# Layer 2's masked attention: the subtraction of the row maxima moves from GpSimd to VectorE

## The chip, the core and the metric

The kernel runs on one core of a Trainium2 chip. The metric is the device time of one execution in microseconds. Three executions of the kernel before took 4709.07, 4711.57 and 4712.26 us, the median being 4711.57. Four engines compute: TensorE (PE in the rows, its weight loads PEld), VectorE (DVE), ScalarE (ACT) and GpSimd (POOL). SyncE (SP) issues DMAs. Each engine works through its own list of instructions in order, and they wait for each other on semaphores.

## What is computed

A stack of four layers over x of 64 batch entries x 128 tokens x 128 features. Each layer is a cross attention over a context of 77 tokens and a feed-forward part (experts, or in layer 2 a self attention). The part that matters is layer 2's cross attention: 16 heads of 8 features, whose scores get a large negative number where the mask is 1, and then a softmax over the 77 keys:

```python
h = layernorm(x)
q, k, v = heads(h @ WqT + bq), heads(ctx @ WkT + bk), heads(ctx @ WvT + bv)
scores = q @ k.T / sqrt(8) + mask * -1e9      # 64 x 16 x 128 x 77
p = softmax(scores)                           # exp(scores - max) / sum
x = x + merge(p @ v) @ WoT + bo
```

## The kernel before, in words

The layers run one after the other. `attention_layer` builds four of the eight stages: layer 1's cross attention (no mask), layer 2's (mask), layer 2's self attention, and layer 3's (top 64 of the keys). An item is one batch entry. x stays in SBUF, and each stage passes over the 64 items in a software pipeline: each engine has a function `step(s, ...)` that lists what it does in step s, for item s and for its neighbours, and `run_slots` runs it, the first and last steps written out and the rest in a loop of four steps a turn.

For item s with a mask, in the order of the data:

- TensorE `scores(s)` (line 311, eight matmuls) writes the scores of four groups of four heads into PSUM banks 0 to 3.
- VectorE `subtract_max(s, half)`, once for each half of 8 heads: line 651 adds the mask times -1e9 to the scores and writes them to T in SBUF (two instructions of 128x308), which frees the PSUM banks; line 658 takes each head's maximum (128x616 to 128x8).
- GpSimd `less_maxima(s, half)` (line 559) subtracts the maxima from T in place, 128x616, and signals `T0` or `T1`.
- One step later, TensorE `turn_scores` (line 366) transposes T head by head, in four groups of four heads; ScalarE takes the exponential (line 474) and TensorE multiplies with V (`weigh_values`, line 381).
- Two steps later ScalarE copies the product (448), TensorE turns it back (`turn_back`, line 390), and VectorE's `norm_heads` divides by the sum (lines 622 and 627) into O, which TensorE transposes (line 396) and ScalarE copies (503).
- Three steps later TensorE multiplies with Wo (`project_out`, line 404), and VectorE's `residual` adds the result to x (723) and takes statistics (725). The output bias was added to x before that, by GpSimd (541), which waits only for the normalised y (line 599).

VectorE's order in one step: `residual(s-3)`, `subtract_max(s, 0)`, `norm_heads(s-2)`, `subtract_max(s, 1)`, `normalise(s+2)` (line 599), `place_v(s+1)` (714), `spread_k(s+1)` (705). TensorE's: 404, 311, 321, four transposes of each of two groups (366), 337 and 338, 390, the other two groups (366), 396, 350, 381. TensorE's line 404 in step s waits for K of item s (line 705), since they share a PSUM bank, and line 311 needs that K too. T, mx and the other tiles have two buffers, by the item's parity.

Of the kernel before, what the change touches and what calls it, by code (L numbers as in the profile page):

```python
# [9 lines left out]
ALU = mybir.AluOpType  # L10
# [19 lines left out]
def real(i, n=B):  # L30

    return not isinstance(i, int) or 0 <= i < n


def past(i, back):

    return not isinstance(i, int) or i >= back
# [12 lines left out]
def run_slots(eng, step, lead, tail, n=B, slots=2):  # L50


    first = 4
    last = first + (n - max(lead, 2) - first) // slots * slots
    for s in range(-lead, first):
        step(s, s % slots, s // 2)
    with eng.Fori(0, (last - first) // slots) as j:
        h = eng.snap(j * (slots // 2) + first // 2)
        s0 = eng.snap(2 * h)
        for v in range(slots):  # L60
            step(s0 + v, v, h + v // 2 if v > 1 else h)
    for s in range(last, n + tail):
        step(s, s % slots, s // 2)
# [23 lines left out]
def bcast(ap, axis, n):  # L87

    a = ap.unsqueeze(axis)
    shape = list(a.shape)  # L90
    shape[axis] = n
    return a.broadcast_to(shape)
# [30 lines left out]
def norm_gpsimd_rest(pool, m):  # L123

    pool.tensor_tensor(m.RSTD[:, FIRST:B], m.norm_tmp[:, 0, FIRST:B], m.MINUS_HALF[:, FIRST:B], ALU.pow) \
        .then_inc(m.s_norm_b, 1)
# [11 lines left out]
def attention_layer(nc, m, k, w, heads, keys, scale, context=None, mask=None, topk=0, lowrank=False,  # L138
# [24 lines left out]
    q = m.at  # L163
    with ExitStack() as ctx:
        def sb(name, shape, dt=F32):
            return ctx.enter_context(nc.sbuf_tensor(f"a{k}_{name}", shape, dt))
# [14 lines left out]
        mx = sb("mx", [S, 2, heads])  # L181
        T = sb("T", [S, 2, heads * keys])
# [35 lines left out]
        with nc.Block() as block:  # L218
            nload = [0]

            @block.sync
            def _(sp):
                def load(dst, src):
                    sp.dma_start(dst, src).then_inc(m.s_weights, 16)
                    nload[0] += 1
                if lowrank:
                    for n in range(4):
                        load(U[:, n, :], w.U[n])
                        load(V[:, n, :], w.V[n])
                else:  # L230
                    load(Wq[:, :], w.Wq)
                    load(Wk[:, :], w.Wk)
                    load(Wv[:, :], w.Wv)
                    load(Wo[:, :], w.Wo)
                load(bq[:, :], w.bq.unsqueeze(1))
                load(bk[:, :], w.bk.unsqueeze(1))
                load(bv[:, :], w.bv.partition_broadcast(D))
                load(bo[:, :], w.bo.partition_broadcast(D))
                if inner is not None:
                    load(nw[:, :], w.nw.unsqueeze(1))  # L240
                    load(nb[:, :], w.nb.unsqueeze(1))
# [290 lines left out]
        @block.gpsimd  # L532
        def _(pool):
            norm_gpsimd_rest(pool, m)


            def add_bias(i, u):
                pool.wait_ge(q["y"], q.nth("y", i))
                xi = m.X[:, bass.ds(i, 1), :].rearrange("p a d -> p (a d)")
                if inner is None:  # L540
                    pool.tensor_tensor(xi, xi, bo[:, :], ALU.add).then_inc(q["bias"], 1)
                else:
                    pool.tensor_tensor(y0[:, u, :], y0[:, u, :], bo[:, :], ALU.add).then_inc(q["y0"], 1)
                    pool.wait_ge(q["y0"], q.nth("y0", i))
                    pool.tensor_tensor(xi, xi, y0[:, u, :], ALU.add).then_inc(q["bias"], 1)

            def distances(i, u, half):

                t3 = T[:, u, :].rearrange("p (k h c) -> p k h c", k=2, c=keys)[:, half, :, :]
                m3 = mx[:, u, :].rearrange("p (k h) -> p k h", k=2)[:, half, :]  # L550
                pool.wait_ge(q[f"mx{half}"], q.nth(f"mx{half}", i))
                pool.tensor_tensor(t3, bcast(m3, 2, keys), t3, ALU.subtract).then_inc(q[f"distance{half}"], 1)  # L552

            def less_maxima(i, u, half):

                t3 = T[:, u, :].rearrange("p (k h c) -> p k h c", k=2, c=keys)[:, half, :, :]
                m3 = mx[:, u, :].rearrange("p (k h) -> p k h", k=2)[:, half, :]
                pool.wait_ge(q[f"mx{half}"], q.nth(f"mx{half}", i))
                pool.tensor_tensor(t3, t3, bcast(m3, 2, keys), ALU.subtract).then_inc(q[f"T{half}"], 1)  # L559

            def step(s, v, h):
                u, a = v % 2, (v + 1) % 2
                if inner is not None and real(s + 1):
                    pool.wait_ge(q["yT"], q.nth("yT", s + 1))
                    if past(s + 1, 2):
                        pool.wait_ge(q["proj"], q.nth("proj", s + 1, 2))

                    pool.tensor_tensor(yT[:, a, :], xw[:, a, :], m.WIDTH_FEATURES[:, :], ALU.mult) \
                        .then_inc(q["xT"], 1)
                if real(s):  # L570
                    if mask is not None:
                        for half in range(2):
                            less_maxima(s, u, half)
                    if topk:
                        for half in range(2):
                            distances(s, u, half)
                    add_bias(s, u)
                if inner is not None and real(s + 2):
                    pool.wait_ge(q["ivar"], q.nth("ivar", s + 2))
                    pool.tensor_tensor(in_rstd[:, u, :], in_var[:, u, :], m.MINUS_HALF[:, 0:1], ALU.pow) \  # L580
                        .then_inc(q["irstd"], 1)
            run_slots(pool, step, 2, 0, slots=slots)

        @block.vector
        def _(dve):
# [44 lines left out]
            def subtract_max(i, u, h, half):  # L630

                banks = slice(2 * half, 2 * half + 2)
                raw = PS[:, banks, 0:hpg * keys].rearrange("p g (a c) -> p g a c", c=keys)
                t4 = T[:, u, :].rearrange("p (g a c) -> p g a c", a=hpg, c=keys)[:, banks, :, :]
                t3 = T[:, u, :].rearrange("p (k h c) -> p k h c", k=2, c=keys)[:, half, :, :]
                m4 = mx[:, u, :].rearrange("p (g a) -> p g a", a=hpg)[:, banks, :]
                m3 = mx[:, u, :].rearrange("p (k h) -> p k h", k=2)[:, half, :]
                if topk:
                    dve.wait_ge(q[f"copied{half}"], q.nth(f"copied{half}", i))
                    if past(i, 2):  # L640
                        dve.wait_ge(q[f"distance{half}"], q.nth(f"distance{half}", i, 2))
                    dve.tensor_reduce(m3, t3, AX, ALU.max).then_inc(q[f"mx{half}"], 1)  # L642
                    return
                dve.wait_ge(q["scores"], q.nth("scores", i))
                if past(i, 2):
                    turned = f"PT{turns // 2 * (half + 1) - 1}"
                    dve.wait_ge(q[turned], q.nth(turned, i, 2))
                if mask is not None:
                    dve.wait_ge(q[f"mask{u}"], h * 16 + (16 + mask_base))
                    for g in range(2):  # L650
                        last = dve.scalar_tensor_tensor(
                            out=t4[:, g, :, :], in0=bcast(mk[:, u, :], 1, hpg), scalar=-1.0e9,
                            in1=raw[:, g, :, :], op0=ALU.mult, op1=ALU.add)
                    last.then_inc(q[f"sfree{half}"], 1)
                    dve.wait_ge(q[f"sfree{half}"], q.nth(f"sfree{half}", i))
                    if past(i, 2):
                        dve.wait_ge(q[f"T{half}"], q.nth(f"T{half}", i, 2))
                    dve.tensor_reduce(m3, t3, AX, ALU.max).then_inc(q[f"mx{half}"], 1)  # L658
                    return
                dve.tensor_reduce(m4, raw, AX, ALU.max).then_inc(q[f"mx{half}"], 1)  # L660
                dve.wait_ge(q[f"mx{half}"], q.nth(f"mx{half}", i))
                dve.tensor_tensor(t4, raw, bcast(m4, 3, keys), ALU.subtract).then_inc(q[f"sfree{half}"], 1)
# [1810 lines left out]
```

## Time and profile before

| what | value |
| --- | --- |
| median of three executions | 4711.57 us |
| the profiled execution, its own time | 4709.07 us |
| its span in the profile | 4707.3 us |
| TensorE matmuls in flight | 3198.3 us (68%) |
| VectorE busy | 3460.5 us (74%) |
| ScalarE busy | 2187.9 us (46%) |
| GpSimd busy | 1542.8 us (33%) |
| L559 on GpSimd, 128 instructions | 157.7 us, 1232 ns each |
| L658 on VectorE, 128 instructions | 101.8 us, 795 ns each |
| stage of the change | about 2130 to 2540 us |

A row of the trace names the line of the kernel (L559), the engine, the operation and the tiles written and read (out<-in). The granted clock is TensorE's, as a share of 2.4 GHz; the two levels are 1.2 and 2.4 GHz, so 0.5 and 1.0. Durations of one instruction can overlap the next one's start by some tenths of a microsecond, so distances are better taken from start to start.

### The profile page before, as it was taken

How to read it: one execution, taken by the hardware profiler on the slowest of the kernel's cores; microseconds unless marked ns; L12 is line 12 of the kernel's file. 1: busy time of each engine (PE TensorE's matmuls, PEld its weight loads, DVE VectorE, ACT ScalarE, POOL GpSimd, SP SyncE). 2: the span in 40 equal slices, each digit the busy share in tenths (PEclk: the TensorE clock that was granted, in tenths of full speed). 3: DMA queues.
4: the chain of work that ended last, by engine and by line, in shares of the span. 5: the costliest groups of instructions: out<-in, count | busy, mean ns of one | idle time of the engine just before them, and what ended most of it. 6: DMA issues, size and time to landing. Idle time of an engine off the chain costs nothing. (4 is left out here: it accounts for less than half of the span.)

```text
span 4707.3 us, 84497 instructions
## 1 busy us (share of the span) xinstructions
PE 3198.3 (68%) x23496; PEld 1934.2 (41%) x23496; DVE 3460.5 (74%) x13185; ACT 2187.9 (46%) x3945; POOL 1542.8 (33%) x1304
## 2 busy tenths in 40 slices
PE   4777769998888799998886666555555555532154
PEld 1222224444666344436665444433343343421143
DVE  6999976666887566557886888788888888844348
ACT  5999973333555344444554333344444444410020
POOL 5777750001000222224444222211111111167751
PEclk9999989999999899999998999766655655555575
DMA  2000013000000000000000000000000000020026
GB/s 63 4 4 4 4 67 151 0 0 8 6 6 6 20 1 0 0 0 17 13 12 10 0 0 0 8 3 3 3 3 3 3 3 3 2 102 10 1 81 190
DMA packets 110377, 95.82 MB, mean 20 GB/s; under 512 B 64780, under 2 KB 95704, under 8 KB 107005
## 3 DMA queue, kind: packets, MB, share of 16 engines
q1 hardware_dynamic: 86654, 78.97, 5.8%
q0 software_dynamic: 14336, 10.87, 0.7%
q10 hardware_dynamic: 9216, 4.20, 0.3%
q14 instruction: 124, 1.02, 0.1%
q8 instruction: 47, 0.77, 0.1%
HBM read 55.57 MB, written 57.97 MB: 24 GB/s over the span
## 5 line engine op out<-in xcount | busy, mean ns | idle before, releaser
L366 PE MATMUL PS<-IDENT,a_T 128*77 128x128 f32 (+1 forms) x3584 | 603.2, 314 | 20.9 <-ACT a_xw L455 15.5
L939 ACT ACTIVATE l_H<-l_H 128x2048 f32<-128x2048 f32 (+2 forms) x256 | 598.8, 2750 | 2.9 <-POOL l_H L991 2.7
L366 PEld LDWEIGHTS PS<-IDENT,a_T 128*77 128x77 f32 (+1 forms) x3584 | 512.4, 177 | 63.2 <-issue 33.9
L991 POOL TENSOR_TENSOR l_H<-l_feat,l_text 128x4096 f32<-128x4096 f32 x64 | 450.6, 7041 | 131.0 <-PE PS L895 130.3
L552 POOL TENSOR_TENSOR a_T<-a_mx,a_T 128x616 f32<-128x616 f32 x128 | 155.6, 1217 | 903.1 <-DVE a_mx L642 902.9
L895 PE MATMUL PS<-l_H,l_wide 128*32 128x512 f32 (+1 forms) x2560 | 331.4, 594 | 163.4 <-ACT l_H L939 163.3
L474 ACT ACTIVATE a_Pr<-PS 77x512 f32<-77x512 f32 (+1 forms) x640 | 376.9, 592 | 108.3 <-PE PS L366 101.2
L1013 DVE TENSOR_TENSOR l_H<-PS,l_text 128x2048 f32<-128x2048 f32 (+1 forms) x192 | 412.0, 2147 | 2.1 <-ACT l_text L966 2.1
L404 PE MATMUL PS<-a_Wo,a_OT 128*128 128x128 f32 x384 | 109.6, 375 | 371.2 <-DVE a_vaug L714 309.0
L460 ACT ACTIVATE a_yT<-PS 128x128 f32<-128x128 f32 x192 | 53.3, 278 | 626.8 <-PE PS L321 626.8
L381 PE MATMUL PS<-a_Pr,a_vaug 77*32 77x128 f32 (+1 forms) x7168 | 278.5, 291 | 29.5 <-ACT a_Pr L472 23.2
L1933 POOL DMA_INDIRECT expert_rows<-e3r_row,e3r_rows_at x256 | 255.5, 998 | 90.6 <-issue 90.0
L311 PE MATMUL PS<-a_kblk,a_qT 32*128 32x308 f32 (+1 forms) x2048 | 244.8, 554 | 15.1 <-DVE a_kblk L705 6.8
L404 PEld LDWEIGHTS PS<-a_Wo,a_OT 128*128 128x128 f32 x384 | 70.3, 229 | 421.9 <-issue 323.8
L559 POOL TENSOR_TENSOR a_T<-a_T,a_mx 128x616 f32<-128x616 f32 x128 | 157.7, 1232 | 219.6 <-DVE a_mx L658 219.6
L470 ACT ACTIVATE a_Pr<-PS 77x512 f32<-77x512 f32 x256 | 150.7, 589 | 156.8 <-PE PS L366 156.5
L381 PEld LDWEIGHTS PS<-a_Pr,a_vaug 77*32 77x32 f32 (+1 forms) x7168 | 189.1, 114 | 81.1 <-issue 54.6
L1658 POOL TENSOR_TENSOR e_acc<-e_acc,e_prod 128x512 f32<-128x512 f32 x112 | 143.0, 1277 | 239.7 <-DVE e_prod L1676 239.7
L119 POOL TENSOR_TENSOR RSTD<-norm_tmp,MINUS_HALF 128x24 f32<-128x24 f32 x8 | 33.4, 4178 | 564.4 <-DVE norm_tmp L112 564.4
L678 DVE MATCH_REPLACE8 a_T<-a_r,a_T 128x77 f32<-128x77 f32 x1024 | 213.7, 224 | 0.0
L696 DVE MATCH_REPLACE8 a_T<-a_r,a_T 128x77 f32<-128x77 f32 x1024 | 213.6, 224 | 0.0
L1676 DVE SCALAR_TENSOR_TENSOR e_prod<-PS,e_b,e_up 128x512 f32<-128x512 f32 x128 | 96.0, 750 | 158.7 <-PE PS L1575 158.5
(287 smaller groups left out, 8144.9 us busy)
## 6 DMA issues: line engine op xcount, KB each, us to landing
expert_shares<-e_zero SPq DMA_DIRECT2D x16, 1024.0 KB, 22.0
e3c_four<-expert_shares SPq DMA_DIRECT2D x64, 256.0 KB, 3.2
e3x_xin<-expert_rows SPq DMA_DIRECT2D x32, 200.0 KB, 2.5
expert_rows<-e_zero SPq DMA_DIRECT2D x6, 1024.0 KB, 8.7
a_cT<-in_ctxT SPq DMA_DIRECT2D x128, 38.5 KB, 1.7
X<-in_x SPq DMA_DIRECT2D x8, 512.0 KB, 7.2
e_w<-in_L_ffn_w SPq DMA_DIRECT2D x1, 4096.0 KB, 13.6
expert_rows<-e3r_row,e3r_rows_at POOLq DMA_INDIRECT x256, 2.1
```

The costliest lines, as they stand in the source:

```text
L311: last = pe.matmul(PS[:, g, 0:hpg * keys], qT[32 * g:32 * g + 32, u, :], kblk[32 * g:32 * g + 32, u, :], start=True, stop=True, tile_posit ...
L366: last = pe.transpose(PS[0:keys, 4 + g % 2, j * S:(j + 1) * S], T[:, u, c:c + keys], m.IDENT[:, :])
L381: last = pe.matmul(PS[32 * j:32 * j + 32, 6, g * S:(g + 1) * S], vaug[:, v, c * 32:c * 32 + 32], Pr[:, u, c * S:(c + 1) * S], start=(p == ...
L404: last = pe.matmul(out_ps, OT[:, u, :], Wo[:, :], start=True, stop=True)
L474: act.activation(part, turned, ACT.Exp).then_inc(q[f"P{g}"], 1)
L678: last = dve.match_replace(t3[:, h, :], r1[:, u, 8 * h:8 * h + 8], t3[:, h, :], FAR)
L696: last = dve.match_replace(t3[:, h, :], r2[:, u, 8 * h:8 * h + 8], t3[:, h, :], FAR)
L895: last = pe.matmul(PS[32 * j:32 * j + 32, 4 + u, 0:cols], wide[:, 32 - r:64 - r], H[:, u, CH * c * S:CH * c * S + cols], start=(r == 0), s ...
L939: act.activation(cells, cells, ACT.Tanh).then_inc(q[f"tanh{part}"], 1)
L991: pool.tensor_tensor(H[:, a, lo * S:hi * S].rearrange("p (t f) -> p t f", f=S), bcast(feat[:, a, :], 1, hi - lo), bcast(text[:, a, lo:hi], ...
L1013: dve.tensor_tensor(H[:, u, lo * S:hi * S].rearrange("p (t f) -> p t f", f=S), bcast(PS[:, 1 + u, 0:S], 1, hi - lo), bcast(text[:, u, lo:h ...
L1933: pool.indirect_dma_start(out=m.rows[:, :], out_offset=bass.IndirectOffsetOnAxis(ap=rows_at[:, u, g * K + k:g * K + k + 1], axis=0), in_=r ...
```

## The change

In the stage with a mask, the subtraction of the maxima is VectorE's. `less_maxima` is gone from GpSimd; in `subtract_max` VectorE waits for its own maximum and subtracts it in place, and that instruction now signals `T0` or `T1`. VectorE's wait, ahead of the maximum, for GpSimd's pass two items back is gone. Nothing else is changed; the other stages have the same instructions.

```diff
@@ gpsimd
-            def less_maxima(i, u, half):
-
-                t3 = T[:, u, :].rearrange("p (k h c) -> p k h c", k=2, c=keys)[:, half, :, :]
-                m3 = mx[:, u, :].rearrange("p (k h) -> p k h", k=2)[:, half, :]
-                pool.wait_ge(q[f"mx{half}"], q.nth(f"mx{half}", i))
-                pool.tensor_tensor(t3, t3, bcast(m3, 2, keys), ALU.subtract).then_inc(q[f"T{half}"], 1)
-
...
                 if real(s):
-                    if mask is not None:
-                        for half in range(2):
-                            less_maxima(s, u, half)
                     if topk:
@@ vector, subtract_max
                     last.then_inc(q[f"sfree{half}"], 1)
                     dve.wait_ge(q[f"sfree{half}"], q.nth(f"sfree{half}", i))
-                    if past(i, 2):
-                        dve.wait_ge(q[f"T{half}"], q.nth(f"T{half}", i, 2))
                     dve.tensor_reduce(m3, t3, AX, ALU.max).then_inc(q[f"mx{half}"], 1)
+                    dve.wait_ge(q[f"mx{half}"], q.nth(f"mx{half}", i))
+                    dve.tensor_tensor(t3, t3, bcast(m3, 2, keys), ALU.subtract).then_inc(q[f"T{half}"], 1)
                     return
```

VectorE's list in the loop of this stage before, from the mask's addition of half 0 to the normalisation (the ISA and REGISTER_ALU rows reckon the index of the loop):

```order
1142 L651 SCALAR_TENSOR_TENSOR a_T<-a_mk,PS 128x308 x2
1143 L657 REGISTER_ALU
1144 L658 TENSOR_REDUCE a_mx<-a_T 128x8
1145 L622 RECIPROCAL a_rec<-PS 128x16
1146 L626 REGISTER_ALU
1147 L627 TENSOR_TENSOR a_O<-PS,a_rec 128x128
1148 L651 SCALAR_TENSOR_TENSOR a_T<-a_mk,PS 128x308 x2
1149 L658 TENSOR_REDUCE a_mx<-a_T 128x8
1150 L599 ISA
```

The same piece after, where the line numbers are ten lower (line 641 is the mask's addition, 646 the maximum, 648 the new subtraction, 612 and 617 `norm_heads`):

```order
1150 L641 SCALAR_TENSOR_TENSOR a_T<-a_mk,PS 128x308 x2
1151 L646 TENSOR_REDUCE a_mx<-a_T 128x8
1152 L648 TENSOR_TENSOR a_T<-a_T,a_mx 128x616
1153 L612 RECIPROCAL a_rec<-PS 128x16
1154 L616 REGISTER_ALU
1155 L617 TENSOR_TENSOR a_O<-PS,a_rec 128x128
1156 L641 SCALAR_TENSOR_TENSOR a_T<-a_mk,PS 128x308 x2
1157 L646 TENSOR_REDUCE a_mx<-a_T 128x8
1158 L648 TENSOR_TENSOR a_T<-a_T,a_mx 128x616
1159 L589 ISA
```

Each maximum has a subtraction behind it, the first of them ahead of `norm_heads`. GpSimd's list in the same loop before, two steps of it:

```order
156 L559 TENSOR_TENSOR a_T<-a_T,a_mx 128x616 x2
157 L541 ISA
158 L541 TENSOR_TENSOR X<-X,a_bo 128x128
159 L558 REGISTER_ALU
160 L559 TENSOR_TENSOR a_T<-a_T,a_mx 128x616 x2
161 L541 ISA
162 L541 TENSOR_TENSOR X<-X,a_bo 128x128
```

and after, where only the bias addition is left:

```order
149 L541 ISA
150 L541 TENSOR_TENSOR X<-X,a_bo 128x128
151 L538 REGISTER_ALU
152 L541 ISA
153 L541 TENSOR_TENSOR X<-X,a_bo 128x128
```

The two subtractions of a step have left GpSimd's list, so the bias addition is its only instruction there.

## Rows read from the trace of the kernel before

**Rows 1.** Windows. Columns: stretch, length, then busy us (count), clock, DMA share, GB/s.
```profile
1150.00:1500.00 350.00, 312.73 (x3784) 241.07 (x3788) 282.82 (x613) 191.43 (x448) 24.96 (x55) 1.00 0.03 6
2150.00:2500.00 350.00, 309.74 (x3738) 236.71 (x3738) 285.77 (x715) 189.41 (x440) 158.33 (x165) 1.00 0.06 13
2600.00:2980.00 380.00, 261.10 (x2777) 173.40 (x2777) 307.88 (x832) 144.45 (x333) 104.51 (x223) 0.94 0.00 0
```

**Rows 2.** Waits, 2150 to 2500 us: total us, times, longest.
```profile
DVE X L723 <- PE PS L404: 39.3, 55, 0.7
DVE a_rec L622 <- PE PS L390: 5.9, 27, 0.3
POOL a_T L559 <- DVE a_mx L658: 192.1, 110, 2.6
PE PS L404 <- DVE a_kblk L705: 29.9, 55, 0.6
```

**Rows 3.** Timeline of VectorE, one item: start, us, engine, line, operation, count, idle before.
```profile
2299.66 0.53 DVE L705 SCALAR_TENSOR_TENSOR a_kblk<-PS,a_bk,HEAD 128x308 f32<-128x308 f32 x1
2300.90 0.29 DVE L723 TENSOR_TENSOR X<-PS,X 128x128 f32 x1 [0.71 <-PE PS L404]
...
2301.56 0.86 DVE L651 SCALAR_TENSOR_TENSOR a_T<-a_mk,PS 128x308 f32<-128x308 f32 x2
2302.46 0.80 DVE L658 TENSOR_REDUCE a_mx<-a_T 128x8 f32<-128x616 f32 x1
2303.43 0.26 DVE L622 RECIPROCAL a_rec<-PS 128x16 f32<-128x16 f32 x1 [0.17 <-PE PS L390]
...
2303.93 0.85 DVE L651 SCALAR_TENSOR_TENSOR a_T<-a_mk,PS 128x308 f32<-128x308 f32 x2
2304.81 0.80 DVE L658 TENSOR_REDUCE a_mx<-a_T 128x8 f32<-128x616 f32 x1
2305.52 0.34 DVE L599 TENSOR_SCALAR a_y<-X,MEAN,RSTD 128x128 f32 x1
...
2305.97 0.53 DVE L705 SCALAR_TENSOR_TENSOR a_kblk<-PS,a_bk,HEAD 128x308 f32<-128x308 f32 x1
2307.21 0.29 DVE L723 TENSOR_TENSOR X<-PS,X 128x128 f32 x1 [0.71 <-PE PS L404]
```

**Rows 4.** Timeline of TensorE, the same item and the next one's start.
```profile
2300.29 0.46 PE L404 MATMUL PS<-a_Wo,a_OT 128*128 128x128 f32 x2 [0.54 <-DVE a_kblk L705]
2300.68 0.80 PE L311 MATMUL PS<-a_kblk,a_qT 32*128 32x308 f32 x8
...
2303.01 0.38 PE L390 MATMUL PS<-IDENT,a_oT 128*128 128x128 f32 x2
...
2307.87 1.27 PE L366 MATMUL PS<-IDENT,a_T 128*77 128x128 f32 x8
```

**Rows 5.** Timeline of GpSimd, the same item.
```profile
2303.33 1.22 POOL L559 TENSOR_TENSOR a_T<-a_T,a_mx 128x616 f32<-128x616 f32 x1 [2.30 <-DVE a_mx L658]
2305.68 1.25 POOL L559 TENSOR_TENSOR a_T<-a_T,a_mx 128x616 f32<-128x616 f32 x1 [1.13 <-DVE a_mx L658]
```

**Rows 6.** Timeline of VectorE in layer 1, no mask.
```profile
1304.26 0.79 DVE L660 TENSOR_REDUCE a_mx<-PS 128x8 f32<-128x616 f32 x1
1305.09 0.80 DVE L662 TENSOR_TENSOR a_T<-PS,a_mx 128x616 f32<-128x616 f32 x1
1305.80 0.34 DVE L599 TENSOR_SCALAR a_y<-X,MEAN,RSTD 128x128 f32 x1
```

**Rows 7.** TensorE at its lower clock, and its wait in the self attention (2600:2900).
```profile
2131.47 0.63 PE L350 MATMUL PS<-a_yT,a_Wq 128*128 128x128 f32 x2
...
2134.84 1.41 PE L311 MATMUL PS<-a_kblk,a_qT 32*128 32x308 f32 x8 [2.74 <-DVE a_kblk L705]
...
2134.00:2137.00 3.00, 2.16 (x12) 1.36 (x13) 1.43 (x5) 0.28 (x1) 1.58 (x2) 0.50 0.13 26
...
PE PS L407 <- DVE a_kblk L705: 54.9, 44, 1.4
```

## The prediction

> **What bounds the kernel now.** The change touches one stage only, the masked cross attention of layer 2, so I read the trace by stretch first. The windows show it in its steady part (2150 to 2500 us): TensorE has matmuls in flight for 309.74 of 350 us (88%), VectorE is busy for 285.77 (82%), GpSimd for 158.33 (45%), at the full granted clock [rows 1]. By busy shares alone TensorE would be the bound and VectorE would have 18% to spare. The waits say otherwise. VectorE's only real waits are 39.3 us in 55 times for the matmul of line 404 and 5.9 us for line 390, and line 404 itself waits for VectorE's line 705 [rows 2]. So 55 items (batch entries) pass in 350 us, 6.36 us each.
>
> The reader should follow one item in VectorE's timeline [rows 3]. Line 705 (the block-diagonal K of the next item) starts at 2299.66. It releases project_out on TensorE, which starts at 2300.29 [rows 4]; its result releases line 723 at 2300.90. From there VectorE goes through its instructions with hardly a stop (one wait of 0.17 us at line 622) to the next line 705 at 2305.97, and 1.24 us later the next line 723 starts at 2307.21. That is a closed loop: one pass over VectorE's list, in order, plus a hand-off through TensorE in which VectorE cannot work ahead, because line 723 is the next in its queue. What is added to VectorE's list between 723 and 705 lengthens the item; the 0.71 us in the hand-off cannot take it up.
>
> GpSimd is not in that loop. It waits 192.1 us for the maxima in the same stretch [rows 2]. Its pass over half 1 starts at 2305.68 and ends at 2306.93 [rows 5]. The transposes of that item start at 2307.87, with half 0 [rows 4], and half 1 comes behind them; so the subtraction has at least 0.94 us of slack where it stands.
>
> **What goes.** 128 passes of GpSimd over 128x616, 1.22 and 1.25 us each [rows 5], and the wait of VectorE's maximum for the pass two items back, which never shows among VectorE's waits [rows 2]. Removing them shortens nothing in the loop: 0 us. GpSimd's other work there, the bias addition, waits for y (line 599) and now starts right behind it; the residual needs it a whole item later or more. TensorE's wait for T now ends at VectorE's pass, which is done in the same step as before, so the transposes, one step later, are still not late.
>
> **What comes.** VectorE gets a pass over 128x616 in float32, in place in SBUF, behind each maximum, and must wait for that maximum. The nearest row is the unmasked layer 1, where line 662 does the same shape behind line 660, with its first operand in PSUM: 0.80 us long, starting 0.83 us after the maximum (1304.26 to 1305.09), and the next instruction, which does not depend on it, starts 0.71 us later (1305.80) [rows 6]. I take these for the new pass; the 0.03 us between the maximum's end and the pass is what the added wait costs, and all that stands behind it in VectorE's queue waits with it. Bounds for the pass itself: as long as the maximum over the same 128x616 in SBUF, 0.80 us [rows 3], or as long as GpSimd's, 1.22 us [rows 5], which would be 128 x 0.42 = 54 us more; VectorE's own row is the near one by far, and I keep the other end for no more than the chance of anything else.
>
> Half 1: today the maximum starts at 2304.81 and line 599 at 2305.52, 0.71 us. After: 0.83 + 0.71 = 1.54. Added: 0.83 us, all of it on the loop.
> Half 0: today the maximum starts at 2302.46 and the reciprocal at 2303.43, 0.97 us, because it waits for line 390; the mean wait is 5.9 / 55 = 0.11 us over a floor of 0.71, so 0.82. After: 1.54, and line 390 ended at 2303.39 [rows 4], 1.7 us after L651's start at 2301.56, while the reciprocal now could not start before 2304.00. The wait is swallowed. Added: 0.57 by the row, 0.72 by the mean; I take 0.64.
> Sum: 1.47 us an item (1.40 to 1.55), times 64 items = 94 us (90 to 99). The reciprocal's delay also moves O, its transpose (line 396), the copy and the last exponential, and so line 381, by some 0.6 us; but TensorE today waits 29.9 / 55 = 0.54 us ahead of line 404 [rows 2], and that gap grows by 1.47, so it still waits for line 705.
>
> **The clock.** TensorE's work an item does not grow, so its busy share falls from 88% to about 5.63 / 7.83 = 72%, and the idle time gathers in one place, ahead of line 404 (0.54 us now, some 1.4 to 2.0 then). The granted clock is 1.00 at 88 and 89% [rows 1]. In the self attention, at 69% [rows 1] with waits of up to 1.4 us ahead of its own output projection, line 407 [rows 7], it is 0.94: with levels of 1.2 and 2.4 GHz that is 12% of the time at the lower one. I expect something like it here. What it costs is the hand-off: at a granted 0.50, line 311's eight matmuls take 1.41 us against 0.80, and line 350's pair, of the shape of line 404's, takes 0.63 against 0.46 [rows 4, 7]; line 723 waits for the second, L651 for the first, together up to 0.78 us for an item whose hand-off falls into such a stretch. With one item in five: 0.2 x 0.78 x 64 = 10 us; one in two gives 25, none 0. I take 12, for what of the item's other matmuls comes late too.
>
> The Trainium skill's TensorE: Matmul & The Clock Gate (HAM oscillation — how this bites in real kernels) ties the fall to waits between bursts that are longer than any expected here; by it the term is 0 and the time that of rival (a). The self-attention row has falls with short waits, and the measurement goes ahead of the page.
>
> The sum is made against the profiled execution, 4709.07 us (span 4707.3), 2.5 us under the median of the runs shown: 4709 + 94 + 12 = **4815 us**, 2.2% slower.
>
> **Rivals.**
> (a) The clock stays at 1.00: 4709 + 94 = 4803. For it: 72% is more than the 69% of the self attention, and the rest of the item is dense. Against it: the longest wait is longer.
> (b) The clock falls in half the hand-offs or more: 4709 + 94 + 25 = 4828, and 4853 if in all. For it: the transposes' cover of the gap is thin; against it: even the self attention keeps 0.94.
> (c) VectorE has 18% to spare and TensorE sets the pace. Then of the 1.6 us added an item, VectorE's idle 64.2 / 55 = 1.17 us takes up most, and 0.43 x 64 = 28 us are left: 4737. For it: busy shares. Against it: TensorE's wait for line 705, in all 55 items.
> (d) Not slower: the subtraction on GpSimd is on the path, T being late for the transposes. Then the move saves 1.23 - 0.80 = 0.43 us a pass, two an item, 128 x 0.43 = 55 us: 4654. It decides if T's end is what L366 waits for. GPSIMD Engine Reference (Engine selection) of the Trainium skill would make this move on sight, a two-input elementwise operation being faster on VectorE; the durations, 1.22 against 0.80, agree with it. Against it: no wait of TensorE for T in 350 us, and GpSimd's own 192.1 us of waiting.
> (e) GpSimd's passes now hold VectorE up, and it gets faster without them. L651's pair takes 0.85 us at 2303.93, in the middle of a GpSimd pass (2303.33 to 2304.55), and 0.86 at 2301.56, with GpSimd idle [rows 3, 5]: nothing to win. To break even it would need 1.47 us an item.
>
> **Chances.** Forecast 0.60, (a) 0.20, (b) 0.14, (c) 0.03, (d) with (e) 0.01, anything else 0.02. The range goes from a little under (a), with the lower sum of 90 (4799), to a little over the half case of (b): 4797 to 4834. A difference of 0.2% (9 us) can be told from none in this kernel. Slower by more than that: 0.98; within it 0.01; faster 0.01.
>
> **What would show it.** In the profile after: 128 passes on VectorE, about 800 ns each, starting 0.83 us behind their maximum; VectorE busy about 86 to 88% there; an item of 7.8 to 8.0 us instead of 6.36; no wait left at the reciprocal; line 723 still waiting some 0.6 to 0.75 us for the output projection, TensorE waiting 1.4 us or more ahead of it; GpSimd with the bias alone; a granted clock of 0.9 to 1.0 in this stage; every other stage as long as before to within 3 us. I am wrong if the item stays under 7 us (the loop was not VectorE's), if the pass differs clearly from 0.80 us, or if the clock falls well under 0.9.

## The result, and the profile after

The changed kernel took 4828.21 us (median of four, 4818.7 to 4835.57) against 4710.62 for the kernel before: 1.0247 times as long, 95% interval 1.0234 to 1.026. It is slower, as forecast, and inside the range, 13 us over the middle of 4815; the time is that of rival (b), 4828, which is looked at below. The profiled execution took 4828.26 us, 119 more than the profiled one before.

First, is the loss where it was looked for? The maxima of the stage (the view of one source line: instruction, count, shortest/median/longest in ns, first and last start) give the stage's length. In the kernel after:

```profile
L646 DVE TENSOR_REDUCE a_mx<-a_T x128: 794/795/796, 2131.9 to 2647.6; 128x8 f32<-128x616 f32 x128
```

and in the kernel before:

```profile
L658 DVE TENSOR_REDUCE a_mx<-a_T x128: 794/795/796, 2131.5 to 2533.4; 128x8 f32<-128x616 f32 x128
```

The stage begins at the same time and lasts 515.7 us from the first maximum to the last instead of 401.9: 113.8 of the 119 us. The windows and waits of the kernel after, for the stretches of [rows 1] and [rows 2]:

```profile
1150.00:1500.00 350.00, 312.50 (x3796) 240.88 (x3786) 282.71 (x616) 190.71 (x445) 25.41 (x56) 1.00 0.03 6
2150.00:2500.00 350.00, 275.31 (x2898) 214.11 (x2888) 288.65 (x640) 146.88 (x340) 19.50 (x43) 0.89 0.05 10
...
DVE X L713 <- PE PS L404: 32.6, 43, 1.0
DVE a_rec L612 <- PE PS L390: 9.9, 17, 0.8
DVE a_T L641 <- PE PS L311: 3.3, 6, 0.7
...
PE PS L404 <- DVE a_kblk L695: 55.4, 43, 1.5
```

Layer 1 is as it was. In the masked stage 43 items pass in 350 us instead of 55, 8.14 us each. VectorE's busy share hardly moves, 81.7 to 82.5%, so busy shares do not even show what happened: it has more to do in each item and each item is longer. TensorE's share drops from 88 to 79%, and its wait ahead of the output projection (line 404) grows from 0.54 to 55.4 / 43 = 1.29 us an item. The granted clock is 0.89 and not 1.00. And VectorE waits in three places instead of two.

One item whose first part runs at the full clock, VectorE's timeline, and the window on that part:

```profile
2304.19 0.84 DVE L641 SCALAR_TENSOR_TENSOR a_T<-a_mk,PS 128x308 f32<-128x308 f32 x2
2305.07 0.80 DVE L646 TENSOR_REDUCE a_mx<-a_T 128x8 f32<-128x616 f32 x1
2305.90 0.80 DVE L648 TENSOR_TENSOR a_T<-a_T,a_mx 128x616 f32<-128x616 f32 x1
2306.61 0.25 DVE L612 RECIPROCAL a_rec<-PS 128x16 f32<-128x16 f32 x1
...
2307.99 0.80 DVE L646 TENSOR_REDUCE a_mx<-a_T 128x8 f32<-128x616 f32 x1
2308.82 0.80 DVE L648 TENSOR_TENSOR a_T<-a_T,a_mx 128x616 f32<-128x616 f32 x1
2309.54 0.34 DVE L589 TENSOR_SCALAR a_y<-X,MEAN,RSTD 128x128 f32 x1
...
2311.24 0.29 DVE L713 TENSOR_TENSOR X<-PS,X 128x128 f32 x1 [0.72 <-PE PS L404]
...
2304.00:2308.00 4.00, 3.53 (x32) 2.88 (x30) 3.86 (x10) 2.45 (x6) 0.00 (x0) 1.00 0.00 0
```

Against [rows 3] each maximum is followed after 0.83 us by a pass of 0.80 us, and the next instruction comes 0.71 us later: as the rows of layer 1 had it [rows 6]. The hand-off still costs 0.72 us. The next item, VectorE, then TensorE, then the window on it:

```profile
2312.89 0.80 DVE L646 TENSOR_REDUCE a_mx<-a_T 128x8 f32<-128x616 f32 x1
2313.72 0.80 DVE L648 TENSOR_TENSOR a_T<-a_T,a_mx 128x616 f32<-128x616 f32 x1
2315.06 0.26 DVE L612 RECIPROCAL a_rec<-PS 128x16 f32<-128x16 f32 x1 [0.55 <-PE PS L390]
...
2311.92 1.91 PE L366 MATMUL PS<-IDENT,a_T 128*77 128x128 f32 x8
2313.62 0.55 PE L337 MATMUL PS<-a_cT,a_Wk 128*128 128x77 f32 x2
2313.97 0.63 PE L338 MATMUL PS<-a_Wv,a_cT 128*77 128x128 f32 x2
2314.39 0.63 PE L390 MATMUL PS<-IDENT,a_oT 128*128 128x128 f32 x2
...
2311.00:2315.00 4.00, 4.00 (x25) 3.57 (x25) 3.04 (x6) 1.47 (x3) 0.00 (x0) 0.61 0.00 0
```

Here the granted clock is low just behind the hand-off, 0.61 from 2311 to 2315 us. The first eight transposes take 1.91 us, against 1.27 with the full clock [rows 4], everything up to line 390 is late, and the reciprocal waits 0.55 us for it: the wait that I had written off.

### The profile page after: what moved, and what is told of

It reads as the page before. It is cut to its first block and busy times, and to the rows that moved or that the text cites. A ratio compares the mean times of both kernels' runs of the same rounds, so it can differ in the third digit from the quotient of the medians.

```text
span 4826.5 us, 84373 instructions
## 1 busy us (share of the span) xinstructions
PE 3253.8 (67%) x23496; PEld 1981.1 (41%) x23496; DVE 3560.6 (74%) x13313; ACT 2188.5 (45%) x3945; POOL 1388.4 (29%) x1176
## 5 line engine op out<-in xcount | busy, mean ns | idle before, releaser
L366 PE MATMUL PS<-IDENT,a_T 128*77 128x128 f32 (+1 forms) x3584 | 630.5, 326 | 20.8 <-ACT a_xw L455 15.3
L366 PEld LDWEIGHTS PS<-IDENT,a_T 128*77 128x77 f32 (+1 forms) x3584 | 543.6, 185 | 59.2 <-issue 33.9
L541 POOL TENSOR_TENSOR X<-X,a_bo 128x128 f32 (+1 forms) x192 | 87.6, 457 | 829.4 <-DVE a_y L589 829.4
```

The lines of the kernel that those rows point to most:

```text
L366: last = pe.transpose(PS[0:keys, 4 + g % 2, j * S:(j + 1) * S], T[:, u, c:c + keys], m.IDENT[:, :])
```

## The experiments

Two theories stood. Theory: VectorE's list and its hand-off through TensorE are the loop; 94 us are two passes an item, and the rest is TensorE's lower clock. Rival: the passes themselves cost more than 1.47 us an item. Behind them, the rivals of the prediction.

### e1_warm: the wait filled

In the changed kernel, masked stage only, six matmuls an item ahead of line 404:

```diff
                     weigh_values(use, (v - lag) % 2, (v - lag) % slots)
+                if mask is not None and real(s):
+                    pe.wait_ge(q["sfree0"], q.nth("sfree0", s))
+                    for _ in range(6):
+                        pe.matmul(PS[:, 0, 384:512], m.IDENT[:, :], m.IDENT[:, :], start=True, stop=True)
```

> The changed kernel, and in the masked stage TensorE does six extra 128x128 matmuls an item, in the time in which it waits for line 695 (K); their result is used by nothing. Theory: of the 117 us that the change cost, 94 are VectorE's two passes an item and some 20 are TensorE's lower clock (granted 0.89 in the stage instead of 1.00). With its wait filled the clock should stay at 1.00, the item go from 8.14 to 7.85 us, and the time to 4805 us (4800 to 4810). Rival: the passes cost more on VectorE than 1.47 us an item and the clock is only beside it; then 4826 or more, whatever the clock.

Measured: 4808.2 us, ratio 1.0206 (1.0189 to 1.0223). Windows, VectorE's waits, and the added matmuls on TensorE (line 441):

```profile
2150.00:2500.00 350.00, 322.87 (x3579) 254.14 (x3569) 301.49 (x674) 154.74 (x359) 20.40 (x45) 1.00 0.06 10
...
DVE X L717 <- PE PS L404: 32.2, 45, 0.7
...
2306.18 1.60 PE L441 MATMUL PS<-IDENT 128*128 128x128 f32 x12
```

More work on TensorE made the kernel 20 us faster (4808.2 against 4828.21). The clock is 1.00 again, the waits for lines 390 and 311 are gone, and the one left is the hand-off's 0.72 us. The stage is 492.9 us long by its maxima (2131.4 to 2624.3), 91.0 over the kernel before: the two passes alone, 1.42 us for each of 64 items. The stage gives back 22.8 us, and the waits say where: (32.6 + 9.9 + 3.3) / 43 = 1.07 us an item in the changed kernel and 32.2 / 45 = 0.72 here, 0.35 x 64 = 22. That is the price of the low clock. The rival, 4826 us or more whatever the clock, is out.

### e2_half0 and e3_half1: one half at a time

One half of the heads on VectorE, the other left with GpSimd (whose pass two items back VectorE still waits for, for that half):

```diff
-                        for half in range(2):
-                            less_maxima(s, u, half)
+                        less_maxima(s, u, 1)          # e3: 0
...
+                    if half == 0:                    # e3: 1
+                        dve.wait_ge(q[f"mx{half}"], q.nth(f"mx{half}", i))
+                        dve.tensor_tensor(t3, t3, bcast(m3, 2, keys), ALU.subtract).then_inc(q[f"T{half}"], 1)
```

> Only half 0 of the heads is subtracted on VectorE, half 1 stays with GpSimd. Theory: the pass is on VectorE's loop but takes the place of the wait for line 390, so 0.64 us an item, 41 us, 4750 us, at a clock of 1.00 or little under it. Rival (each half costs the same, 58 us of the 117): 4768. Rival (TensorE paces the loop and takes up VectorE's idle 1.17 us an item): 4709.

> Only half 1 of the heads is subtracted on VectorE, half 0 stays with GpSimd. Theory: 0.83 us an item, nothing hides it: 53 us, 4762 us, at a clock of 1.00 or little under it. Rival (the halves cost the same): 4768. Rival (TensorE takes it up): 4709.

Measured: 4751.98 us for half 0 (ratio 1.0087, 1.0067 to 1.0107), as forecast, and 4786.35 for half 1 (1.016, 1.014 to 1.018), 24 over the forecast. Windows of e2, at a clock of 0.99:

```profile
2150.00:2500.00 350.00, 289.15 (x3365) 215.24 (x3365) 293.47 (x693) 170.71 (x397) 82.33 (x100) 0.99 0.06 11
```

and windows and VectorE's waits of e3:

```profile
2150.00:2500.00 350.00, 282.21 (x3128) 220.88 (x3128) 275.98 (x643) 158.67 (x368) 74.89 (x92) 0.92 0.06 11
...
DVE X L725 <- PE PS L404: 34.1, 46, 1.0
DVE a_rec L621 <- PE PS L390: 19.7, 26, 1.6
DVE a_T L650 <- PE PS L311: 2.9, 6, 0.6
```

The forecast for e3 had the clock at 1.00 or little under it, and it was 0.92; the wait for line 390 is 19.7 us, over three times that of before. Both are misses. That the excess was the clock was now a guess to be tested.

### e5_half1_warm: half 1 with the wait filled

e3 with four such matmuls an item as in e1.

> The kernel with only half 1 subtracted on VectorE, and four extra 128x128 matmuls an item on TensorE ahead of its wait for K, used by nothing. That kernel without them took 4786 us, 24 more than forecast, at a granted clock of 0.92. Theory: the 24 us are the low clock, and the pass of half 1 is worth 0.8 us an item; with the clock held at 1.00 the item is 7.15 us and the time 4712 + 53 = 4765 (4758 to 4768). Rival: half 1 costs more for another reason (its place just ahead of y, V and K); then it stays at 4780 or more.

Measured: 4760.54 us, ratio 1.0102 (1.0084 to 1.0121):

```profile
2150.00:2500.00 350.00, 326.67 (x3704) 256.71 (x3702) 291.86 (x682) 168.09 (x390) 79.83 (x98) 1.00 0.06 11
...
DVE a_rec L625 <- PE PS L390: 5.5, 24, 0.3
```

The clock is 1.00, the wait for line 390 is back at 5.5 us, and 26 us are gone, 21 of them by the stage's maxima (e3's go from 2130.8 to 2606.4). Half 1 costs 52.7 us by the stage's maxima (2128.9 to 2583.5, against 401.9 us), 0.82 an item; half 0 cost 44.4 (e2, 2132.3 to 2578.6), 0.69, at a clock a little under full. Together 97, against the 91.0 of both at full clock; no run explains the 6 us between.

### e4_no_subtraction: neither engine subtracts

The changed kernel without the subtraction: the maxima are still taken, and the maximum itself now signals `T0` or `T1`.

```diff
-                    dve.tensor_reduce(m3, t3, AX, ALU.max).then_inc(q[f"mx{half}"], 1)
-                    dve.wait_ge(q[f"mx{half}"], q.nth(f"mx{half}", i))
-                    dve.tensor_tensor(t3, t3, bcast(m3, 2, keys), ALU.subtract).then_inc(q[f"T{half}"], 1)
+                    dve.tensor_reduce(m3, t3, AX, ALU.max).then_inc(q[f"T{half}"], 1)
```

> Leaves out the subtraction of the maxima in the masked stage on every engine; the maxima are still taken and the rest is as before. Theory: GpSimd's passes stood beside the loop and held nobody up, so the time is that of the kernel before, 4709 us within 5, the item 6.36 us. Rival (they were on the path): 4654. Rival (they slowed VectorE by sharing the memory's access): faster by a share of 1.47 us an item, 4615 to 4700.

Measured: 4712.1 us, ratio 0.9997 (0.9987 to 1.0007), against 4713.5 for the kernel before, run beside it. VectorE's waits:

```profile
DVE X L711 <- PE PS L404: 39.5, 55, 0.7
DVE a_rec L612 <- PE PS L390: 6.2, 27, 0.3
```

These are the rows of before [rows 2] to within 0.3 us. GpSimd's 128 passes were free in the kernel before: taking them away shortened neither the time nor a wait on VectorE's loop. Rivals (d) and (e) fall with one run.

### e6_fill_before and e7_fill_after: work for the hand-off

If VectorE stands still for 0.71 us an item while TensorE does line 404, work that depends on nothing there should fit in. The same move in the kernel before (e6) and in the changed one (e7):

```diff
-                if inner is None and real(s + 2):
-                    normalise(s + 2, u)
                 if real(s + 1):
                     place_v(s + 1, (v + 1) % slots)
                     if k_ready == "k":
                         spread_k(s + 1, a)
+                if inner is None and real(s + 2):
+                    normalise(s + 2, u)
```

> The kernel before, with the normalisation of the item after next (line 599) moved in VectorE's order from ahead of V's bias to behind K (line 705), in the three cross attentions. Theory: VectorE's loop has a hand-off of 0.71 us through TensorE in which it stands still; line 599 depends on nothing there and fits in, so layers 1 and 2 lose 0.25 us an item each, 32 us in all, none in layer 3, whose hand-off is already covered: 4681 us (4675 to 4695). Rival (TensorE, in flight for 88% of the time, sets the pace): 4712, no change. Rival (y comes too late for line 321 or the bias for the residual): slower.

> The changed kernel with the same move of the normalisation. Theory: 16 us in layer 1 and 16 in the masked stage, a few more if TensorE's shorter waits raise its clock: 4828 - 32 = 4796 us (4785 to 4803), still slower than the kernel before. Rival (in the changed kernel TensorE's low clock sets the item): only layer 1's 16 us, 4812.

Measured: e6 4681.59 us, ratio 0.9935 (0.9921 to 0.9948), 30 us faster than the kernel before and the best of all kernels here. Windows and waits:

```profile
1150.00:1500.00 350.00, 325.93 (x3978) 251.21 (x3976) 295.12 (x641) 199.53 (x466) 26.34 (x58) 1.00 0.04 7
2150.00:2500.00 350.00, 322.56 (x3914) 246.82 (x3902) 323.87 (x746) 197.16 (x458) 163.69 (x173) 1.00 0.07 13
...
DVE a_rec L622 <- PE PS L390: 6.2, 29, 0.3
DVE X L723 <- PE PS L404: 0.6, 1, 0.6
```

58 and 57 items now pass where 56 and 55 did. The hand-off's 39.3 us of waiting in [rows 2] are 0.6, but most of that is no work won: line 599 itself takes 0.82 us there instead of 0.34 (the last section shows why) and fills the wait by its length. The gain is the 0.25 us an item that line 599 took in its old place: the stage's maxima go from 2117.2 to 2503.3, 15.8 us shorter. e7 took 4788.28 us (1.0162, 1.0147 to 1.0178), 40 us under the changed kernel, 8 more than the 32 of the move, and its clock rose to 0.94 in the stage:

```profile
2150.00:2500.00 350.00, 275.46 (x3071) 210.37 (x3071) 304.25 (x678) 155.39 (x360) 20.88 (x46) 0.94 0.06 10
```

The stage was 25.6 us shorter by its maxima (2114.5 to 2604.6 against 515.7 us), of which the move itself, at the forecast 0.25 us an item, is 16. That the other 10 are the clock's is argued from the shorter waits at the reciprocal and the mask's addition, and no run holds the clock still here.

## Why the prediction was right, and where it was not

**The loop.** Right. The item is VectorE's list plus a hand-off through TensorE; e4 shows that GpSimd was beside it, e6 that the hand-off was a real standstill. Rival (c), TensorE as the pace, falls with e6, where TensorE has 92% of the time in flight and the item still gets shorter.

**The price of the two passes.** Nearly right. 94 us forecast, 91.0 measured at full clock (e1); 0.83 us forecast for half 1 and 0.82 measured (e5), 0.64 for half 0 and 0.69 measured at a clock of 0.99 (e2). The rows of an unmasked layer gave duration and distance of an operation that the masked layer did not have.

**The clock.** The term was mis-sized: 12 us forecast, 22.8 measured as the difference of e1. The step that failed is "The wait is swallowed", at line 390. That holds at full clock (e1 has no such wait) and not at the low one. Of the 12 us, 10 stood for the hand-off and for the mask's addition, which waits for line 311, and 2 for every other matmul. In the changed kernel the item's excess of 0.35 us is 0.04 in the hand-off, 0.08 at the mask's addition and 0.23 at the reciprocal. Times 64 items, that is 8 us where 10 had been put, and 15 where 2 had been: two thirds of the excess came by the way that I had closed. (The margin was also misread there: line 390 ended 1.83 us behind the start of line 651, 2303.39 less 2301.56, and not 1.7. At full clock it changes nothing.)

The level of the clock was off too: I expected something like the self attention's 0.94, and 0.89 was granted, 22% of the time at the lower level instead of 12. TensorE's busy share was no guide to it: e3 has 81% in flight and 0.92, while the self attention has 69% and 0.94. Nor does the single wait ahead of the output projection part the two, since the self attention has 54.9 / 44 = 1.25 us of it [rows 7], near the 1.29 here, and a second wait besides:

```profile
PE PS L396 <- DVE a_O L627: 28.5, 44, 0.7
```

What made the clock lower here than there is not shown. What is shown: with the wait ahead of line 404 filled (e1, e5) the granted clock was 1.00.

**Rival (b) and luck.** (b) forecast 4828 us, the measured time, from a clock that is low in half of the hand-offs, at 0.39 us an item. The hand-off grew by 0.04 us an item, and the clock was low for 22% of the time, so (b) has the number and not the way to it. The range held the result because its upper end had been drawn for (b). By its parts the 13 us over the middle are 3 less for the passes, 11 more for the clock, and 5 outside the stage's maxima.

**The signs.** Besides "no wait left at the reciprocal" and the low end of the clock, 0.9, these missed: VectorE busy for 86 to 88% (82.5; e1, at full clock, has 86.1), an item of 7.8 to 8.0 us (8.14; 7.78 in e1), and TensorE waiting 1.4 us or more ahead of line 404 (1.29). The self attention behind the stage was as before, 0.95 from 2720 to 3100 us; layer 3's experts were a little over the 3 us allowed, as told below.

The rule of TensorE: Matmul & The Clock Gate (HAM oscillation — how this bites in real kernels) in the Trainium skill that the prediction weighed would have made the clock's term nothing, rival (a), 4803 us. e1 measured that rival's world, 4808 us, but only with the wait filled by hand; as the kernel stands, with waits of at most 1.5 us, the granted clock was 0.89.

The five microseconds of the 119 that lie outside the stage's maxima are not explained. By the first and last starts of the same lines in the two profiled executions, about 1 us comes by the end of the self attention and 3 to 4 in layer 3's experts, whose instructions are the same; executions of the kernel before differ by more than that among themselves (4705.48 to 4717.04 us over all of them). No run was made on it.

## What to carry to other kernels

Ask of an operation that is to be moved to a faster engine whether it is on the loop that sets the pace, not which engine does it faster: here an operation of 1.23 us that cost nothing was exchanged for one of 0.80 us that cost 0.7 to 0.8 us each time. An engine that is 82% busy can still be the bound, when the rest of its time is a wait that its order of work does not let it fill; look there for what to reorder first, as e6 did for 30 us. And when a change makes TensorE wait longer, do not read its clock off its busy share (81% went with 0.92 here, 69% with 0.94), and work out the waits that "are swallowed" again with the durations of the lower clock: the reciprocal's wait was none in e1 and 0.23 us an item in the changed kernel.

## What the runs showed of the hardware

More matmuls gave a shorter time: 12 records (six fp32 products) an item, 1.60 us of TensorE, took the granted clock of the stage from 0.89 to 1.00 and 20 us off the kernel.

VectorE can be held by GpSimd after all, in a case that the kernel before did not have. In e6 line 599 stands where GpSimd's pass over half 1 is running (VectorE, then GpSimd):

```profile
2297.03 0.53 DVE L705 SCALAR_TENSOR_TENSOR a_kblk<-PS,a_bk,HEAD 128x308 f32<-128x308 f32 x1
2297.48 0.82 DVE L599 TENSOR_SCALAR a_y<-X,MEAN,RSTD 128x128 f32 x1
2298.27 0.29 DVE L723 TENSOR_TENSOR X<-PS,X 128x128 f32 x1
...
2296.99 1.22 POOL L559 TENSOR_TENSOR a_T<-a_T,a_mx 128x616 f32<-128x616 f32 x1 [1.23 <-DVE a_mx L658]
```

It takes 0.82 us instead of 0.34 [rows 3] and ends at 2298.30, just after GpSimd's pass at 2298.21. By line, in e6's masked stage and in its layer 1, where GpSimd has no such pass:

```profile
L599 DVE TENSOR_SCALAR a_y<-X,MEAN,RSTD 128x128 f32 (+1 forms) x57 | 46.6, 817 | 0.0
...
L599 DVE TENSOR_SCALAR a_y<-X,MEAN,RSTD 128x128 f32 (+1 forms) x58 | 19.3, 333 | 0.0
```

In e7, without the passes on GpSimd, it is 333 ns in the masked stage as well. The Trainium skill's SBUF — State Buffer (SBUF: two separate sides) describes it: VectorE and GpSimd share a pair of ports, and who comes first has it for the whole instruction, against VectorE's two-port instructions. The durations agree, 817 ns beside the passes and 333 without; that line 599 is such an instruction no run shows. The half microsecond cost nothing here, since it fell into the hand-off: line 723 starts 1.24 us behind line 705, as before.
